# A gated four-layer network on eight cores: three of its layers issue the same instructions in new orders on TensorE, VectorE and ScalarE

## The chip, the cores and the metric

The kernel runs on the eight cores of one Trainium2 chip (cores 0 to 3 on one die, 4 to 7 on the other). The time of a run is that of its slowest core, in microseconds of the device. A batch holds four sequences, and two cores work on each. On a core five engines run their own instruction streams and meet at semaphores: TensorE (PE, matrix products; PEld are its weight loads), VectorE (DVE), ScalarE (ACT), GpSimd (POOL) and SyncE (SP, which starts the transfers).

## The reference

A sequence has 512 tokens of 128 values. Each of the four layers takes the same form: the input is normalized, goes through an attention and through a feed-forward part, and the one gates the other.

```python
for L in (0, 1, 2, 3):
    xn = layernorm(x)
    x = x + attention[L](xn) * silu(ffn[L](xn))

# L0 attention: 16 heads of 64 share one key and value head; keys and queries
#   are l2-normalized; 2 null keys stand ahead; causal behind a prefix of 64
# L0 ffn: sigmoid router, best 2 of 8 experts (128 -> 512 -> 128, gelu) and a shared one
# L1 attention: 16 heads of 64, biased, causal
# L1 ffn: softmax router, best 2 of 8 experts silu(a) * b (128 -> 2*128 -> 128) and a shared one
# L2: two Mamba scans, forward and backward, and six layers of local attention
# L3 attention: 16 heads of 8, causal
# L3 ffn: softmax router, best 2 of 8 experts (128 -> 256 -> 128, gelu)
probs = softmax(q @ k.T / scale + causal); heads = probs @ v
h = gelu(x @ w1[e]); acc = acc + weight[e] * (h @ w2[e])
```

The feed-forward parts compute every expert for every token and weigh the results, with a weight of zero for those that the router did not choose.

## The kernel before, in words

Each layer is a stage with a program of its own for each engine: a normalization, the layer and an update x + s * gate. Within the first, second and fourth layer, attention and experts run interleaved. Attention is cut into units. In the first layer a unit is 16 queries with all their heads (32 units, 66 to 514 keys), in the second a pair of heads and a tile of 128 queries (32 units, 128 to 512 keys), in the fourth 64 queries and 4 of the 16 heads, for the half of the sequence that the core owns (the two cores of a sequence share the fourth layer's queries). Each unit has two halves (h = 0, 1). The class Attention holds the steps of unit n:

- scores(n) on TensorE (L231, with a mask product at L226 ahead of it or at L238 behind it) waits until the exponentials have read the scores of unit n-2 out of the same banks;
- maxima(n) on VectorE (L245), exps(n) on ScalarE (L261, two exponentials, one for each half; the table of Exp is loaded at L64 if another one is in);
- inverse_sums(n) on VectorE (L268) and, in the first and second layer, scale(n) on GpSimd (L274);
- turn(n, h) on TensorE (L301, with L299 for a fifth block of keys) transposes the probabilities of one half; the copy out of the accumulator is made by VectorE for h = 0 and by ScalarE for h = 1 (L312, L314, both under the name copy_turned);
- pv(n) on TensorE (L331 in the first two layers, L338 in the fourth), the product with the values, waits for both copies and for the collect of unit n-1;
- collect(n) on ScalarE (L777, L1145, L2495) takes the result out. In the fourth layer VectorE divides first (divide, L351) and TensorE turns the result (turn_out, L2490). In the first two layers an output product (OutProduct, L693) follows after each tile of 128 queries.

The class Mixture holds the experts. In the first and fourth layer hidden(i) (L557) is one 128-wide part of an expert's hidden layer (four parts to an expert and nine experts in the first layer, two parts and eight experts in the fourth). VectorE copies each part out (copy_hidden, L570, L572) and the next hidden(i+1) waits for that copy, as there is one bank. After the last part of an expert ScalarE computes gelu over the whole expert (L581) behind a load of the Gelu table, then TensorE's outputs(i) (L592) multiplies by the second weights, and VectorE adds the result (add_up, L599, L604). outputs(i) waits also for the copies of the hidden parts up to i+3. In the second layer an expert is hidden_half(e, 0), silu on ScalarE (L644), hidden_half(e, 1) (both products L635), gate_values on VectorE (L651) and gated_outputs (L658).

What sets the order of the work is written out by hand. Each engine's program of such a layer ends in a loop over slots, and slot(m) calls the steps of that engine in a fixed order, each with an offset of its own, such as turn(m - 6, 0) or hidden(m - 1); a step whose index does not exist does nothing. In the second layer an expert's steps come in every third slot. Engines run these streams in order, so the offsets and the order within a slot decide what stands ahead of a waiting instruction. The slots of GpSimd and SyncE do not appear: GpSimd simply runs scale(n) for n = 0, 1, 2 and so on. In the fourth layer the keys go out to memory and come back in another layout before scores(0) can begin (l_kT by DMA), and in the code TensorE's wait for it stands at scores(0) alone (kT_loaded).

## Time and profile before

| | us |
|---|---|
| median of 3 runs | 1174.79 |
| lowest and highest of the 3 | 1174.66, 1178.08 |
| the profiled execution's own time | 1174.14 |
| its span, core 1, the slowest | 1172.3 |
| spans of the eight cores | 1159.5 to 1172.3 |
| TensorE busy | 958.5 (82%) |
| VectorE busy | 749.1 (64%) |
| ScalarE busy | 697.1 (59%) |
| GpSimd busy | 360.0 (31%) |

The profiled execution's time is 1.84 us longer than its span, the part before the first and behind the last instruction that the trace holds. By their lines the stages stand in the trace of core 1 at about these times: the first layer up to 212 us, the second to 380, the third to 1040, the fourth to the end. TensorE's granted clock is shown as a share of full speed: 1.00 is 2.4 GHz and 0.50 is 1.2 GHz. In the forty slices of the page TensorE is at nine tenths and more in the middle of the first layer and through most of the third, and low where stages meet. Times in the rows further down are microseconds from the start of the span, on core 1.

### The profile page before, as it was taken

Reading aid. Unit: us, or ns where it says so; the run is one execution under the profiler, and the core shown is the slowest. Engines: PE = TensorE matmul, PEld = TensorE weight load, DVE = VectorE, ACT = ScalarE, POOL = GpSimd, SP = SyncE. Lnnn points to the kernel's source line nnn. Section 1 sums busy time; section 2 is a strip of 40 time slices with the busy share of each in tenths; the row PEclk is TensorE's granted clock in tenths of the full one; section 3 lists DMA queues with packets and bytes.
Section 4 is the critical chain, followed back from the end, with each engine's and each line's share of the span. In section 5 each row is a group of like instructions: output and inputs, shape, how many; then the busy total and the mean of one; then the engine's idle time right before and its main releaser. Section 6 shows DMA issues by size and latency. Waiting matters only on the chain. (4 is left out here: it accounts for less than half of the span.)

```text
span 1172.3 us, 22787 instructions; the slowest of 8 cores (1159.5 to 1172.3 us)
## 1 busy us (share of the span) xinstructions
PE 958.5 (82%) x8091; PEld 671.5 (57%) x8091; DVE 749.1 (64%) x1566; ACT 697.1 (59%) x1939; POOL 360.0 (31%) x345
## 2 busy tenths in 40 slices
PE   3789998389997416799999999999999998635997
PEld 2356676245665103576767667666766667523776
DVE  3644553224564336888898988989898896223453
ACT  1456655137775223687777778777877876412674
POOL 1612231102333103454354454444444443110000
PEclk9999998688999566999999999999999998756998
DMA  4200000310000135452333353341452211024000
GB/s 115 103 1 2 1 1 2 93 61 1 1 2 1 32 82 136 102 136 71 84 104 103 82 123 75 74 142 46 101 143 65 63 52 29 1 63 148 1 2 5
DMA packets 36631, 71.76 MB, mean 61 GB/s; under 512 B 11152, under 2 KB 16552, under 8 KB 36520
## 3 DMA queue, kind: packets, MB, share of 16 engines
q1 hardware_dynamic: 36520, 70.31, 22.9%
q8 instruction: 66, 1.08, 0.4%
q14 instruction: 45, 0.37, 0.1%
HBM read 51.16 MB, written 1.05 MB: 45 GB/s over the span
## 5 line engine op out<-in xcount | busy, mean ns | idle before, releaser
L2359 ACT ACTIVATE l2f_p<-ps,l2f_negmax 128x96 f32<-128x96 f32 x384 | 125.9, 341 | 67.1 <-DVE l2f_negmax L2182 66.9
L1967 PE MATMUL ps<-l2f_wqkv,l2f_xsT 128*128 128x512 f32 x288 | 143.8, 623 | 11.3 <-DMA l2f_wqkv<-L_ffn_Wqkv_dram 9.9
L64 ACT ACT_TABLE_LOAD x110 | 141.1, 1283 | 4.4 <-PEq L37 2.5
L274 POOL TENSOR_TENSOR l_p<-l_p,l_rinv 128x256 f32<-128x256 f32 (+18 forms) x64 | 74.8, 1168 | 211.6 <-DVE l_rinv L268 211.6
L1860 POOL TENSOR_TENSOR l2f_cosd<-l2f_cosd,l2f_rn 128x1024 f32<-128x1024 f32 x48 | 91.6, 1909 | 151.0 <-DVE l2f_cosd L2175 151.0
L261 ACT ACTIVATE l_p<-ps,l_negmax 128x128 f32<-128x128 f32 (+27 forms) x160 | 79.5, 502 | 55.6 <-DVE l_negmax L245 54.5
L1902 POOL TENSOR_TENSOR l2f_p<-l2f_p,l2f_rinv 128x384 f32<-128x384 f32 x96 | 80.7, 840 | 68.1 <-DVE l2f_rinv L2190 68.1
L2000 PE MATMUL ps<-l2f_kT,l2f_qT 64*64 64x96 f32 x1536 | 85.6, 251 | 0.0
L1967 PEld LDWEIGHTS ps<-l2f_wqkv,l2f_xsT 128*128 128x128 f32 x288 | 50.4, 195 | 53.8 <-issue 37.2
L2000 PEld LDWEIGHTS ps<-l2f_kT,l2f_qT 64*64 64x64 f32 x1536 | 67.3, 134 | 23.3 <-issue 23.3
L2154 DVE TENSOR_TENSOR l2f_cosd<-ps,l2f_rot 128x1024 f32<-128x1024 f32 x48 | 58.0, 1207 | 33.9 <-ACT l2f_sq L2313 33.9
L2359 ACT ACTIVATION_READ_ACCUMULATOR l2f_p<-ps,l2f_negmax 128x1 f32 x384 | 78.9, 205 | 0.0
L245 DVE TENSOR_REDUCE l_negmax<-ps 128x2 f32<-128x256 f32 (+22 forms) x80 | 60.9, 761 | 24.6 <-PE ps L231 19.1
L2031 PEld LDWEIGHTS ps<-l2f_pT,l2f_vw 96*64 96x64 f32 x1536 | 53.5, 139 | 32.4 <-issue 14.0
L2031 PE MATMUL ps<-l2f_pT,l2f_vw 96*64 96x64 f32 x1536 | 66.6, 230 | 4.8 <-DVE l2f_pT L2199 3.4
L2199 DVE COPY l2f_pT<-ps 96x512 f32<-96x512 f32 x96 | 64.7, 674 | 0.9 <-PE ps L2011 0.9
L301 PE MATMUL ps<-ident,l_p 128*128 128x128 f32 x406 | 63.4, 281 | 0.7 <-POOL l_p L274 0.7
L301 PEld LDWEIGHTS ps<-ident,l_p 128*128 128x128 f32 x406 | 48.0, 145 | 27.4 <-issue 20.9
L1409 POOL TENSOR_TENSOR mamba_ysum<-mamba_ysum,mamba_dBx 128x512 f32<-128x512 f32 x32 | 40.5, 1266 | 72.8 <-DVE mamba_dBx L1401 72.8
L2011 PE MATMUL ps<-ident,l2f_p 128*96 128x128 f32 x384 | 59.7, 278 | 2.8 <-POOL l2f_p L1902 2.8
L312 ACT COPY l_pT<-ps 128x128 f32<-128x128 f32 (+3 forms) x80 | 34.7, 434 | 45.9 <-PE ps L301 45.3
L2182 DVE TENSOR_REDUCE l2f_negmax<-ps 128x4 f32<-128x384 f32 x96 | 52.8, 550 | 13.0 <-PE ps L2000 13.0
(260 smaller groups left out, 2150.8 us busy)
## 6 DMA issues: line engine op xcount, KB each, us to landing
mamba_rows<-mamba_low_rank SPq DMA_DIRECT2D x64, 256.0 KB, 5.8
l2f_wqkv<-L_ffn_Wqkv_dram SPq DMA_DIRECT2D x18, 512.0 KB, 7.7
l2f_vw<-l2f_vt SPq DMA_DIRECT2D x24, 384.0 KB, 4.9
l_w<-L_w_dram SPq DMA_DIRECT2D x10, 768.0 KB, 11.3
l2f_vw<-l2f_vt SPq DMA_DIRECT2D x24, 256.0 KB, 3.8
l2f_wo<-L_ffn_Wo_dram SPq DMA_DIRECT2D x6, 512.0 KB
l2f_vw<-l2f_vt SPq DMA_DIRECT2D x18, 128.0 KB, 2.3
l2f_w<-L_ffn_W_dram SPq DMA_DIRECT2D x6, 344.0 KB
```

The source lines that it names most:

```text
L64: self.nc.scalar.preload_act_table_set(name)
L245: self.nc.vector.tensor_reduce(self.negmax[:, n], self.score_banks(n), AX_X, ALU.max, negate=True).then_inc(self.negmax_ready, 1)
L261: ins = self.nc.scalar.activation(self.p[:, n % self.bufs, h, 0:nk], s[:, h], ACT.Exp, bias=self.negmax[:, n, h:h + 1], accum_out=self.row ...
L274: self.nc.gpsimd.tensor_tensor(self.p[:, n % self.bufs, :, 0:nk], self.p[:, n % self.bufs, :, 0:nk], self.rinv[:, n].unsqueeze(2).broadcas ...
L301: ins = self.nc.tensor.transpose(self.g.ps[:, self.TURN_BANK + h, c * P:(c + 1) * P], self.p[:, n % self.bufs, h, c * P:(c + 1) * P], self ...
L1860: nc.gpsimd.tensor_tensor(heads, heads, rn[:, k].unsqueeze(2).broadcast_to([P, HEADS, DH]), ALU.mult).then_inc(rotated[k], 1)
L1902: nc.gpsimd.tensor_tensor(p[:, i % 2], p[:, i % 2], rinv[:, s, cols].unsqueeze(2).broadcast_to([P, QUAD, KW]), ALU.mult).then_inc(scaled, 1)
L1967: ins = nc.tensor.matmul(g.ps[:, 2 * (k % 2) + hf], xsT[:, WINDOW + t * P:WINDOW + (t + 1) * P], wqkv[:, d % SLOTS, k * HD + hf * 512:k * ...
L2000: ins = nc.tensor.matmul(out[rows, c * KW:(c + 1) * KW], qT[rows, pair, t % 2, j * QB:(j + 1) * QB], kT[rows, pair, w * QB:w * QB + KW], s ...
L2031: ins = nc.tensor.matmul(g.ps[hf * DH:(hf + 1) * DH, 6, c * QB:(c + 1) * QB], vw[:, (QBS * t + j) % (2 * QBS), col:col + DH], pT[:, i % 2, ...
L2199: nc.vector.tensor_copy(pT[:, i % 2].rearrange("p c q -> p (c q)"), g.ps[0:KW, 5]).then_inc(pT_copied, 1)
L2359: ins = nc.scalar.activation(p[:, i % 2, c], g.ps[:, 4, c * KW:(c + 1) * KW], ACT.Exp, bias=negmax[:, s, col:col + 1], accum_out=rowsum[:, ...
```

## The change

The slots of TensorE, VectorE and ScalarE in the first, second and fourth layer get other offsets and another order within the slot. No step is added or removed, each engine issues the same instructions as before (110 table loads in both), and the order within GpSimd and SyncE is as before. The loops run over a longer range, as the offsets are larger; ScalarE's step for the second half is renamed copy_second.

```diff
 # first layer, TensorE
             def slot(m):
-                turn(m - 6, 0)
-                turn(m - 6, 1)
-                turn_weights(m + 1)
-                turn_queries(m - 4)
-                query_product(m + 2)
-                outputs(m - 4)
-                out_product(m - 7)
-                bias_product(m - 5)
-                scores(m - 3)
-                pv(m - 6)
-                hidden(m - 1)
-                turn_keys(m)
+                turn_weights(m + 7)
+                outputs(m + 2)
+                pv(m)
+                turn(m + 1, 0)
+                turn(m + 1, 1)
+                out_product(m)
+                query_product(m + 9)
+                turn_keys(m + 4)
+                hidden(m + 5)
+                bias_product(m + 3)
+                turn_queries(m + 3)
+                scores(m + 4)
-            for m in range(-16, M + 8):
+            for m in range(-26, M + 24):
                 slot(m)
 # first layer, ScalarE
-                squares(m + 3)
-                copy_keys(m)
+                copy_second(m - 8)
+                gelu(m - 5)
+                copy_keys(m + 4)
                 collect(m - 8)
-                copy_queries(m - 2)
-                copy_turned(m - 7)
-                gelu(m - 4)
-                exps(m - 4)
+                exps(m - 5)
+                copy_queries(m + 3)
+                squares(m + 10)
 # second layer, TensorE
                 hidden(m + 2, 1)
-                outputs(m + 1)
-                pv(m + 4)
-                scores(m + 8)
+                hidden(m + 3, 0)
                 turn(m + 6, 1)
-                turn(m + 6, 0)
                 out_product(m + 4)
-                hidden(m + 4, 0)
+                scores(m + 10)
+                pv(m + 5)
+                turn(m + 7, 0)
+                outputs(m + 2)
 # second layer, ScalarE
-                exps(m - 15)
-                silu(m - 19)
-                collect(m - 18)
-                copy_turned(m - 16)
+                collect(m - 19)
+                exps(m - 14)
+                silu(m - 20)
+                copy_second(m - 17)
 # fourth layer, TensorE
-                hidden(m + 3, 0)
+                turn(m, 1)
+                turn_out(m - 1)
+                hidden(m + 4, 1)
                 scores(m + 2)
-                turn_out(m - 1)
-                hidden(m + 3, 1)
-                outputs(m + 2)
+                outputs(m + 3)
+                pv(m)
+                hidden(m + 5, 0)
                 turn(m + 1, 0)
-                pv(m)
-                turn(m + 1, 1)
 # fourth layer, ScalarE
+                copy_second(m - 12)
                 collect(m - 13)
-                gelu(m - 9)
-                exps(m - 10)
-                copy_turned(m - 11)
+                exps(m - 11)
+                gelu(m - 8)
...
```

VectorE's slots in the same layers are changed in the same way. In the first layer they run now copy_s, copy_hidden, maxima, add_up, inverse_sums, copy_turned; in the second inverse_sums, copy_turned, add_up, copy_s, gate_values, maxima; in the fourth add_up, divide, copy_hidden, copy_turned, copy_hidden, inverse_sums, maxima.

On TensorE in the first layer's loop the difference of the two streams repeats from slot to slot. Here is the piece around the outputs of one expert (l_kT and l_qT are keys and queries, l_p the probabilities, l_pT their transposes, l_w and l_h the weights and hidden values of an expert; a row with x2 stands for two matmuls):

```order
 L231 MATMUL ps<-l_kT,l_qT 128x130 x2
 L238 MATMUL ps<-l_later,l_spread 128x16 x2
 L331 MATMUL ps<-l_pT,l_v 64x128 x2
-L557 MATMUL ps<-xnT,l_w 128x512
-L301 MATMUL ps<-ident,l_p 128x128 x2
+L301 MATMUL ps<-ident,l_p 128x128 x2
+L557 MATMUL ps<-xnT,l_w 128x512
+L231 MATMUL ps<-l_kT,l_qT 128x146 x2
+L238 MATMUL ps<-l_later,l_spread 128x16 x2
 L592 MATMUL ps<-l_w,l_h 128x128 x16
-L231 MATMUL ps<-l_kT,l_qT 128x146 x2
-L238 MATMUL ps<-l_later,l_spread 128x16 x2
```

The hidden product L557, which stood ahead of the transposes L301 in every slot, stands behind them, between them and the next scores L231. Where an expert's outputs L592 come, the scores L231 have moved from behind them to ahead of them.

On TensorE at the head of the second layer's loop, before (l_w is an expert's weight; L226 is the mask, L635 the first hidden product of the first expert):

```order
L226 MATMUL ps<-causal,identb 128x128 x2
L231 MATMUL ps<-l_kT,l_qT 128x128 x2
L301 MATMUL ps<-ident,l_p 128x128 x2
L226 MATMUL ps<-causal,identb 128x128 x2
L231 MATMUL ps<-l_kT,l_qT 128x128 x2
L301 MATMUL ps<-ident,l_p 128x128 x2
L331 MATMUL ps<-l_pT,l_v 64x128 x2
L226 MATMUL ps<-causal,identb 128x128 x2
L231 MATMUL ps<-l_kT,l_qT 128x128 x2
L301 MATMUL ps<-ident,l_p 128x128 x2
L635 MATMUL ps<-xnT,l_w 128x512
```

And at the same place after the change:

```order
L301 MATMUL ps<-ident,l_p 128x128 x2
L226 MATMUL ps<-causal,identb 128x128 x2
L231 MATMUL ps<-l_kT,l_qT 128x128 x2
L331 MATMUL ps<-l_pT,l_v 64x128 x2
L301 MATMUL ps<-ident,l_p 128x128 x2
L226 MATMUL ps<-causal,identb 128x128 x2
L231 MATMUL ps<-l_kT,l_qT 128x128 x2
L331 MATMUL ps<-l_pT,l_v 64x128 x2
L301 MATMUL ps<-ident,l_p 128x128
L635 MATMUL ps<-xnT,l_w 128x512
```

Five scores (units 0 to 4) stood ahead of the first L635 from the beginning of the loop, and now there are seven (units 0 to 6), with two value products L331 ahead of it in place of one.

On TensorE at the head of the fourth layer's loop, before (l_kT are the keys that come back by DMA; l_qz the queries):

```order
L557 MATMUL ps<-l_xT,l_w 128x256 x3
L231 MATMUL ps<-l_kT,l_qz 128x64 x2
L238 MATMUL ps<-l_later,l_spread 128x64 x2
L557 MATMUL ps<-l_xT,l_w 128x256 x2
L231 MATMUL ps<-l_kT,l_qz 128x64 x2
L238 MATMUL ps<-l_later,l_spread 128x64 x2
L557 MATMUL ps<-l_xT,l_w 128x256
L592 MATMUL ps<-l_w,l_h 128x128 x8
```

And after the change:

```order
L557 MATMUL ps<-l_xT,l_w 128x256 x6
L231 MATMUL ps<-l_kT,l_qz 128x64 x2
L238 MATMUL ps<-l_later,l_spread 128x64 x2
L592 MATMUL ps<-l_w,l_h 128x128 x8
L557 MATMUL ps<-l_xT,l_w 128x256 x2
```

Three hidden products L557 stood ahead of the first scores L231, and now six; the first expert's outputs L592 follow the first scores at once, where before another three hidden products and the second scores stood between.

## Rows read from the trace of the kernel before

**Rows 1.** Table by stretches: start:end, us, busy (count) by engine, granted clock, DMA share, GB/s.

```profile
core 1: us, PE busy (x) PEld busy (x) DVE busy (x) ACT busy (x) POOL busy (x), PEclk, DMA share, GB/s
45.00:185.00 140.00, 129.83 (x986) 88.83 (x985) 72.28 (x163) 86.17 (x210) 38.87 (x33) 1.00 0.00 1
260.00:366.00 106.00, 103.33 (x840) 67.57 (x841) 57.54 (x141) 79.90 (x208) 37.66 (x31) 0.95 0.01 1
263.00:268.00 5.00, 5.00 (x27) 3.19 (x28) 2.11 (x9) 3.02 (x15) 2.25 (x4) 0.50 0.00 0
...
366.00:377.00 11.00, 9.07 (x103) 7.47 (x100) 3.21 (x6) 5.98 (x13) 2.43 (x2) 1.00 0.00 0
1078.00:1088.00 10.00, 8.87 (x36) 6.28 (x36) 1.83 (x6) 3.74 (x10) 0.00 (x0) 0.50 0.00 0
```

**Rows 2.** TensorE's waits, 45 to 210 us: line, releaser, sum, times, longest.

```profile
PE ps L331 <- DVE l_pT L312: 3.2, 7, 0.7
PE ps L592 <- ACT l_h L581: 3.1, 4, 1.0
PE ps L557 <- DVE gate L604: 1.6, 4, 0.7
...
PE ps L592 <- DVE l_h L570: 0.8, 2, 0.5
```

**Rows 3.** TensorE's timeline, first layer: start, length, operation, [idle time before <-releaser].

```profile
75.43 3.84 PE L592 MATMUL ps<-l_w,l_h 128*128 128x128 f32 x32 [1.04 <-ACT l_h L581]
...
80.58 1.10 PE L557 MATMUL ps<-xnT,l_w 128*128 128x512 f32 x2 [0.48 <-DVE gate L604]
81.51 0.38 PE L301 MATMUL ps<-ident,l_p 128*128 128x128 f32 x2
81.82 0.55 PE L231 MATMUL ps<-l_kT,l_qT 64*128 64x162 f32 x4
...
82.72 0.44 PE L331 MATMUL ps<-l_pT,l_v 128*64 128x128 f32 x4 [0.34 <-DVE l_pT L312]
```

**Rows 4.** ScalarE's timeline ahead of that L592.

```profile
70.48 0.36 ACT L261 ACTIVATE l_p<-ps,l_negmax 128x114 f32<-128x114 f32 x1 [0.86 <-DVE l_negmax L245]
...
72.17 1.28 ACT L64 ACT_TABLE_LOAD   x1
73.47 1.91 ACT L581 ACTIVATE l_h<-l_h 128x2048 f32<-128x2048 f32 x1
```

**Rows 5.** TensorE's timeline at the end of the first layer's loop.

```profile
188.75 1.09 PE L331 MATMUL ps<-l_pT,l_v 128*64 128x128 f32 x16
...
191.06 1.04 PE L301 MATMUL ps<-ident,l_p 128*128 128x128 f32 x8
...
193.84 1.13 PE L557 MATMUL ps<-xnT,l_w 128*128 128x512 f32 x2
...
196.70 0.30 PE L299 MATMUL ps<-ident,l_p 128*128 128x128 f32 x1 [1.18 <-DVE l_pT L314]
...
198.32 2.40 PE L331 MATMUL ps<-l_pT,l_v 128*64 128x128 f32 x20 [0.89 <-issue]
...
204.66 3.94 PE L592 MATMUL ps<-l_w,l_h 128*128 128x128 f32 x32
```

**Rows 6.** ScalarE's timeline at the end of the first layer.

```profile
202.34 1.91 ACT L581 ACTIVATE l_h<-l_h 128x2048 f32<-128x2048 f32 x1
```

**Rows 7.** TensorE's timeline, the first hidden product of the second layer.

```profile
267.98 1.92 PE L635 MATMUL ps<-xnT,l_w 128*128 128x512 f32 x2
```

**Rows 8.** TensorE's timeline, fourth layer.

```profile
1068.94 1.22 PE L557 MATMUL ps<-l_xT,l_w 128*128 128x256 f32 x2 [0.52 <-DVE l_h L572]
1077.91 0.69 PE L231 MATMUL ps<-l_kT,l_qz 32*128 32x64 f32 x4 [7.75 <-DMA l_kT<-k_turn]
...
1083.98 3.75 PE L592 MATMUL ps<-l_w,l_h 128*128 128x128 f32 x16 [0.61 <-DVE l_h L572]
...
1093.88 2.02 PE L592 MATMUL ps<-l_w,l_h 128*128 128x128 f32 x16 [0.61 <-DVE l_h L572]
...
1161.18 3.59 PE L338 MATMUL ps<-l_v,l_pT 128*128 128x32 f32 x16 [0.59 <-ACT s L2495]
```

More of the change, by code:

```diff
@@ L1033, in slot @@
             def slot(m):
-                inverse_sums(m - 3)
-                normalize(m + 5)
-                add_up(m - 3)
-                maxima(m - 2)
-                end_route(m + 10)
-                normalize_keys(m + 7)
-                sum_squares(m + 8)
-                copy_bias(m - 4)
-                copy_hidden(m)
-                copy_turned(m - 4)
-                copy_weights(m + 6)
-                copy_s(m - 5)
-            for m in range(-16, M + 8):
+                copy_s(m + 2)
+                normalize_keys(m + 5)
+                copy_hidden(m + 7)
+                sum_squares(m + 9)
+                maxima(m + 6)
+                copy_weights(m + 7)
+                add_up(m + 5)
+                copy_bias(m + 5)
+                inverse_sums(m + 5)
+                end_route(m + 15)
+                normalize(m + 7)
+                copy_turned(m + 4)
+            for m in range(-26, M + 24):
                 slot(m)
@@ L1086, in exps, with copy_second @@
                 at.exps(act, n)
[L1088 removed]
+            def copy_second(n):
                 at.copy_turned(act, nc.scalar.copy, n, 1)
@@ L1098, in slot @@
             def slot(m):
[L1099 to L1100 removed]
+                copy_second(m - 8)
+                gelu(m - 5)
+                copy_keys(m + 4)
                 collect(m - 8)
[L1102 to L1107 removed]
+                exps(m - 5)
+                copy_queries(m + 3)
+                squares(m + 10)
+            for m in range(-26, M + 24):
                 slot(m)
@@ L1221, in slot @@
                 hidden(m + 2, 1)
-                outputs(m + 1)
-                pv(m + 4)
-                scores(m + 8)
+                hidden(m + 3, 0)
                 turn(m + 6, 1)
-                turn(m + 6, 0)
                 out_product(m + 4)
-                hidden(m + 4, 0)
-            for m in range(-10, M + 19):
+                scores(m + 10)
+                pv(m + 5)
+                turn(m + 7, 0)
+                outputs(m + 2)
+            for m in range(-26, M + 24):
                 slot(m)
@@ L1270, in slot @@
             def slot(m):
+                inverse_sums(m + 10)
+                copy_turned(m + 8)
+                add_up(m + 3)
+                copy_s(m + 6)
                 gate_values(m + 4)
-                add_up(m + 3)
-                inverse_sums(m + 9)
-                maxima(m + 10)
-                copy_turned(m + 8)
-                copy_s(m + 6)
-            for m in range(-10, M + 19):
+                maxima(m + 12)
+            for m in range(-26, M + 24):
                 slot(m)
@@ L1307, in slot @@
             def slot(m):
-                exps(m - 15)
-                silu(m - 19)
-                collect(m - 18)
-                copy_turned(m - 16)
-            for m in range(-10, M + 19):
+                collect(m - 19)
+                exps(m - 14)
+                silu(m - 20)
+                copy_second(m - 17)
+            for m in range(-26, M + 24):
                 slot(m)
@@ L2628, in slot @@
             def slot(m):
-                copy_turned(m)
-                divide(m - 1)
+                add_up(m + 1)
+                divide(m - 2)
                 copy_hidden(m + 3, 0)
-                inverse_sums(m)
+                copy_turned(m - 1)
                 copy_hidden(m + 3, 1)
-                maxima(m + 2)
-                add_up(m + 2)
-            for m in range(-3, M + 13):
+                inverse_sums(m - 1)
+                maxima(m + 1)
+            for m in range(-26, M + 24):
                 slot(m)
@@ L2661, in slot @@
             def slot(m):
+                copy_second(m - 12)
                 collect(m - 13)
-                gelu(m - 9)
-                exps(m - 10)
-                copy_turned(m - 11)
-            for m in range(-3, M + 13):
+                exps(m - 11)
+                gelu(m - 8)
+            for m in range(-26, M + 24):
                 slot(m)
```

8 lines of the change are left out of this document (3 added, 5 removed).

## The prediction, made before the changed kernel had been run

> **What bounds the kernel now.** I read the page's slices first, then TensorE's waits, then its timeline stage by stage, then ScalarE's and VectorE's timelines where TensorE waits for them. In the first layer's loop (45 to 185 us) TensorE is busy 129.83 of 140 us at full clock; in the second layer's, 103.33 of 106 [rows 1]. So these loops are bound by TensorE, and a new order can win back only what it idles: about 10 us in the first layer and under 3 in the second, plus the start and end of each loop. In the first layer the idle time is made of short waits that repeat [rows 2]: the value product L331 (pv) for VectorE's copy of the transposed probabilities, the expert outputs L592 for ScalarE's Gelu or for VectorE's copy of a hidden step, the hidden product L557 (h) for VectorE's add. In the fourth layer the loop cannot begin before a DMA has landed (7.75 us of waiting), runs at half clock behind it (0.50 granted, 1.2 of 2.4 GHz), and then waits 0.61 us ahead of each L592 [rows 1, 8].
>
> I call t the transposes L301, s the scores L231 with their mask, X(n) the step for unit or hidden index n.
>
> **First layer, loop.** The old order on TensorE reads pv(n), h, t(n+1), s, pv(n+1); the new one pv(n), t(n+1), h, s, pv(n+1): h has moved between a transpose and its pv. Lengths from the starts in [rows 3]: h 0.93, t 0.31, s 0.5, pv 0.4.
> - pv. Six waits of 0.66, 0.42, 0.41, 0.39, 0.34 and 0.23 us, 2.45 of the 3.2 in [rows 2] (the other 0.72 is in the tail). The copies are through about 0.9 us after t (81.82 to 82.72 [rows 3]); now h and s, 1.4 us, lie between, which covers them. ScalarE's copy now stands behind a pair of exponentials (0.71 us for two [rows 4]) and a collect, which leaves about 0.1 us to spare in the shortest slots. I take +2.45, bounds 1.5 and 2.5.
> - Outputs for Gelu. 3.1 and 0.8 us now [rows 2]. The new order gives L592(i) one more slot after the transposes that precede Gelu on ScalarE. For i=7 ScalarE has, from the end of pv(3): collect 0.35, exponentials 0.7, copy 0.3, table load 1.3, Gelu 1.9 [rows 4] and 0.1 for a semaphore, 4.65 us; TensorE has t, h, s, pv, t, h, s, 4.0 us. It waits 0.7 where it waited 1.04 [rows 3]. For i=3, at the start, I get 0.9 and for i=11 0.2; after that the TensorE pieces have outgrown the chain (5.1 against 5.0 at i=15). Sum 1.8 against 3.9: +2.1, bounds 1.0 and 3.5.
> - h for the add. From the end of L592 to the next h always takes 1.3 us (79.27 to 80.58 [rows 3]). Now s and pv cover some of it, then pv and t, which are shorter: waits of 0.65, 0.65, 0.2 and 0.2 at the four experts where this is not hidden, against 1.3 at the same places of the 1.6 in [rows 2] (the rest stays in the tail): -0.4.
>
> The loop gives 2.45 + 2.1 - 0.4 = **4.15**. Its start I put at 0 (-1 to +1): the query products, keys and router are reordered, but both orders wait for the same chain of squares, GpSimd power and normalization, and the bias product merely changes sides with a query transpose.
>
> **First layer, tail.** Behind expert 7's L592, pv(29) begins at 188.75 and pv(31) 9.6 us later, at 198.32 [rows 5]. The work ahead of both is the same in both orders. From the one to the other the new order has, in lengths of [rows 5] less the tenth by which records overlap, pv(29) 1.03, t(30) 1.0, h 1.0, pv(30) 1.03 with its copies covered by h, 0.35 for collect, t(31,0) 0.55, the 1.18 us wait for VectorE's copy [rows 5], t(31,1) 0.6, h 1.0, which covers ScalarE's copy: 7.75. So pv(31) is **1.85** earlier. Behind it nothing changes: Gelu of the last expert stands in both orders behind ScalarE's collect of pv(31) and ends at 204.25 [rows 6], and only then the last L592 begins, at 204.66 [rows 5]. The tail runs at half clock (20 matmuls of pv(31) in 2.40 us [rows 5]); if it keeps full clock now it gains 1 more, if the last L592 (3.94) falls to half clock it loses up to 3.8. Bounds -2 and +3.
>
> **Second layer.** t comes one to two slots later behind s and pv one later. The waits sum to 2.7 us up to 366 and 1.9 after it [rows 1], 4.6. I went through the new order slot by slot in the same way: about 0.2 at each of nine experts for SiLU (exponentials, load and SiLU on ScalarE against one slot of TensorE), 0.65 at the start and 1.3 at the end, 3.7: +0.9. Against it stands the clock. From 263 to 268 TensorE is busy all the time and yet at half clock; it rose only behind the first hidden product, L635, 1.92 us long at 267.98 [rows 7]; the mean of 0.95 from 260 to 366 [rows 1] leaves some 10 us at half clock and 1.00 behind that. In the new order two scores, one pv and one transpose more stand ahead of that L635, 17 matmuls as the profile counts them; at 5.00/27 us each [rows 1] they take 3.1 us, of which half is lost: -1.6 (0 if the clock rises anyway, -3.6 if it rises two slots later still). Sum **-0.7**, bounds -4 and +1.2.
>
> The Trainium skill ("TensorE: Matmul & The Clock Gate", section "What's actually happening") says that the throttled clock is the default and that activity releases it. By that rule alone a busy TensorE would rise as early as before and the -1.6 would be 0; the trace agrees for the fourth layer, where the rise follows L592, but not for 263 to 268, so I keep the -1.6.
>
> **Fourth layer.**
> - Start. The DMA chain of the keys is not touched. Three more hidden steps (1.22 and 0.52 of wait each [rows 8], 5.2 us) now run inside its 7.75 us, and so does the first Gelu. Behind the landing come s(0), at once the first L592, then the loop. The second L592 stands at 1093.88 now. In the new order it comes at 1088.1 if the clock rises at the end of the first L592, as it did before (the first L592 at 1083.98 takes 3.75, the second 2.02 [rows 8]), and at 1089.9 if, as now, it is still at half at 1088 [rows 1]; 1.9 us of work that stood ahead of it (s(3), t(1), pv(0) and a small product) is then still to do. Gain 3.9 or 2.1; I take +3.2.
> - Loop. Six waits of 0.61 [rows 8], 3.65, are covered by s, which now lies between h and L592. h behind L592 needs 1.0 us for the add and is covered by pv alone (0.37, later 0.8 and more): 0.6, 0.6, 0.2, 0.2 less the 0.2 it has now, -1.4. Net +2.25, bounds 1 and 3.5.
> - Tail. pv(14) and pv(15) now directly follow their transposes: each waits 0.87 for ScalarE's copy and collect, against 0.4 and 0.59: -0.75. The last pv runs at half clock now (3.59 [rows 8]); if the fall comes one pv earlier, another -1.8.
>
> Sum **+4.7**, bounds 0 and 7.5.
>
> **Sum.** 4.15 + 1.85 - 0.7 + 4.7 = 10.0 us. The profiled execution took 1174.14 us (span 1172.3 and 1.84 around it), 0.65 under the median of 1174.79. So 1164.1 against the one and 1164.8 against the other; I say **1165**.
>
> **Rivals.**
> - *ScalarE becomes the bound of the second layer (slower).* It is the fullest there behind TensorE (79.90 of 106 us [rows 1]), and exponentials and collect now alternate so that each can wait for a pv. If at each of the nine experts a pair of exponentials and the table load (0.71 + 1.28 [rows 4]) come to stand ahead of L635's SiLU, that is 9 x 2.0 = 18 us: 1183. It decides from about 1.1 us at each expert, where it eats the 10. Against it: the old loop idles 0.3 us per expert in all, and one slot still lies between the two hidden halves. Chance 0.07.
> - *The waits only change places.* The loops are full, and a slot that loses its pv wait reaches the Gelu or the add earlier. Then the first layer keeps only half of the 4.15; its tail falls to half clock in the middle of the last L592, which costs half of 3.8 and eats the 1.85; and the fourth layer keeps only its start at 2.1: 1174.8 - 2.1 - 2.1 + 0.7 = 1171.3, at the edge of what can be told. Chance 0.17.
> - *The clock goes the good way in all three places.* First tail at full clock (2.85), no later rise in the second layer (0.9), a rise right behind the first L592 in the fourth (3.9): 1174.8 - 4.15 - 2.85 - 0.9 - 3.9 - 2.25 + 0.75 = 1161.5. Chance 0.18. The rule of the skill's section above, that activity releases the throttle, would give this one; the trace bears it out only in part, as said there.
> - My forecast, 0.58.
>
> **Range and chances.** 0.3% is 3.5 us, about what a measurement of this kernel can tell from no change. The forecast's own range is 1160 to 1171; the good clock with the upper bounds of the loops reaches to about 1157, and the moved waits, with one more place lost, to 1174: 1157 to 1174. Faster than 1171.3 are the forecast, the good clock and a quarter of the moved waits, 0.80; slower 0.07; the rest, 0.13, makes no difference.
>
> **What would show it.** In TensorE's waits of the first layer: L331 for L312 down to the tail's, L592 for L581 under 2 us, L557 for the add at 1.5 to 2. pv(31) 1.8 us nearer to the L592 before it. In the second layer the clock back at full 3 to 4 us later after the first scores, and L635's wait for SiLU still under 2 us in sum. In the fourth, six hidden steps before the first scores, no 0.61 us waits, the second L592 about 10 us after the landing. It is wrong if the first layer's loop does not shorten by 3 us, if a new wait of over 1 us stands at each expert of the second layer, or if half clock lasts past 275 us there.

## The result, and the profile after

The changed kernel takes 1163.44 us (median of 4 runs, 1161.68 to 1164.87), against 1174.72 us before (4 runs); the ratio is 0.9898 with a 95% interval of 0.9874 to 0.9921. That is 11.3 us less; the prediction said 1165. In some executions of any kernel the cores of one die run some per cent longer at a lower granted clock, so here and below medians are over all runs of a kernel and ratios over the undisturbed ones alone. The sum came out near, and two of its four terms did not: the second layer, forecast at -0.7, gained 4.1, and the fourth, forecast at +4.7, lost about 1.

The changed kernel's profiled execution took 1163.22 us; its span is 1161.4 us on core 3. I read core 1 (span 1159.2 us) below, beside core 1 of before. Here are tables by stretches, first of before (columns as in [rows 1]). The four rows are the first layer's loop from the first scores, its end, the second layer from the first scores to the last product, and the fourth layer likewise.

```profile
51.00:185.00 134.00, 124.87 (x961) 86.02 (x961) 68.98 (x157) 82.55 (x205) 32.87 (x32) 1.00 0.00 1
185.00:208.60 23.60, 20.16 (x154) 17.38 (x154) 4.93 (x12) 9.63 (x16) 1.90 (x1) 0.86 0.00 1
260.08:376.77 116.69, 112.37 (x940) 75.05 (x940) 60.57 (x144) 85.88 (x221) 40.09 (x32) 0.96 0.00 1
1077.91:1165.77 87.86, 81.02 (x554) 62.35 (x554) 41.67 (x125) 53.66 (x118) 0.00 (x0) 0.91 0.00 1
```

The same four after the change:

```profile
50.70:180.60 129.90, 123.88 (x962) 82.81 (x961) 71.11 (x157) 83.46 (x208) 34.01 (x32) 1.00 0.00 1
180.60:201.00 20.40, 17.25 (x154) 14.36 (x154) 4.57 (x11) 8.42 (x14) 1.90 (x1) 1.00 0.01 2
252.20:364.80 112.60, 110.05 (x940) 78.08 (x940) 60.94 (x144) 84.78 (x221) 40.09 (x32) 0.94 0.01 1
1063.13:1152.60 89.47, 84.89 (x548) 66.65 (x548) 42.84 (x122) 51.28 (x116) 0.00 (x0) 0.86 0.00 1
```

Read them in pairs: length, TensorE's busy time with its count, and the granted clock near the end of the row. In the first layer the loop is 4.1 us shorter and its end 3.2. In the second the stretch is 4.1 us shorter for the same 940 matmuls, and 2.3 of this is busy time, although the clock stood at half for longer (mean 0.94 against 0.96). In the fourth the idle time fell from 6.8 to 4.6 us, and the busy time rose by 3.9 with six matmuls fewer: the mean clock is 0.86 where it was 0.91.

TensorE's waits in the first layer after the change, 50.7 to 201.2 us (before: [rows 2]):

```profile
PE ps L592 <- ACT l_h L581: 2.8, 3, 1.2
PE ps L592 <- DVE l_h L570: 1.7, 4, 0.9
PE ps L557 <- DVE gate L604: 1.3, 2, 0.7
```

The line of L331 for L312, 3.2 us in seven waits before, is gone altogether. L592's wait for Gelu has become little less (3.1 before), and its wait for VectorE's copy has grown (0.8 before). At the end of that layer (before: [rows 5]):

```profile
184.32 1.09 PE L331 MATMUL ps<-l_pT,l_v 128*64 128x128 f32 x16
...
190.65 0.30 PE L299 MATMUL ps<-ident,l_p 128*128 128x128 f32 x1 [1.07 <-DVE l_pT L314]
...
191.22 1.02 PE L557 MATMUL ps<-xnT,l_w 128*128 128x512 f32 x2
192.28 1.31 PE L331 MATMUL ps<-l_pT,l_v 128*64 128x128 f32 x20
...
197.17 3.84 PE L592 MATMUL ps<-l_w,l_h 128*128 128x128 f32 x32 [1.17 <-ACT l_h L581]
```

From pv(29) to pv(31) it is 7.96 us where it was 9.57, and pv(31) takes 1.31 us, at full clock, where core 1 had 2.40 at half before the change.

The fourth layer on core 1 after the change (before: [rows 8]):

```profile
1063.13 0.69 PE L231 MATMUL ps<-l_kT,l_qz 32*128 32x64 f32 x4 [4.61 <-DMA l_kT<-k_turn]
...
1063.81 3.78 PE L592 MATMUL ps<-l_w,l_h 128*128 128x128 f32 x16
...
1074.40 3.68 PE L592 MATMUL ps<-l_w,l_h 128*128 128x128 f32 x16
...
1131.27 2.05 PE L592 MATMUL ps<-l_w,l_h 128*128 128x128 f32 x16
...
1137.18 1.97 PE L338 MATMUL ps<-l_v,l_pT 128*128 128x32 f32 x16
1138.99 1.68 PE L301 MATMUL ps<-ident,l_p 128*128 128x128 f32 x8
...
1141.66 3.59 PE L338 MATMUL ps<-l_v,l_pT 128*128 128x32 f32 x16 [0.64 <-ACT s L2495]
...
1148.01 3.59 PE L338 MATMUL ps<-l_v,l_pT 128*128 128x32 f32 x16 [0.64 <-ACT s L2495]
```

The second L592 comes 11.3 us behind the landing of the keys (16.0 before), as wanted. But behind the last L592 (1131.27) the clock falls, about 1139, and the last two pv take 3.59 us each; before, only the last one did. Core 6 is the one core on which it did not fall:

```profile
1120.44 2.05 PE L592 MATMUL ps<-l_w,l_h 128*128 128x128 f32 x16
...
1130.22 1.94 PE L338 MATMUL ps<-l_v,l_pT 128*128 128x32 f32 x16 [0.77 <-ACT s L2495]
...
1134.07 1.94 PE L338 MATMUL ps<-l_v,l_pT 128*128 128x32 f32 x16 [0.77 <-ACT s L2495]
```

There the same pv take 1.94 us; the fourth layer takes 81.3 us from its first scores on core 6 and 89.2 to 90.7 on the other seven. All cores issue the same order, so the order alone does not decide the fall: in e3, e7, e8 and e9 below, which have this order too, one to three cores of eight keep full clock to the end as well.

A correction to the text ahead of the prediction: the fourth layer's experts have four hidden parts (512 values, 128 -> 512 -> 128), not two, so an expert's outputs come in every second slot; and outputs(i) waits, by the code, for the copies of the hidden parts up to i+2. No row depends on either.

### The profile page after: what moved, and what is told of

Its sections match the earlier page's. It is cut to its first block and busy times, and to the rows that moved or that the text cites. A ratio compares the mean times of both kernels' runs of the same rounds, so it can differ in the third digit from the quotient of the medians.

```text
span 1161.4 us, 22787 instructions; the slowest of 8 cores (1143.4 to 1161.4 us)
## 1 busy us (share of the span) xinstructions
PE 957.9 (82%) x8091; PEld 673.1 (58%) x8091; DVE 753.8 (65%) x1566; ACT 695.8 (60%) x1939; POOL 359.8 (31%) x345
## 5 line engine op out<-in xcount | busy, mean ns | idle before, releaser
L1967 PE MATMUL ps<-l2f_wqkv,l2f_xsT 128*128 128x512 f32 x288 | 143.7, 623 | 12.3 <-DMA l2f_wqkv<-L_ffn_Wqkv_dram 10.3
L1860 POOL TENSOR_TENSOR l2f_cosd<-l2f_cosd,l2f_rn 128x1024 f32<-128x1024 f32 x48 | 91.6, 1909 | 151.6 <-DVE l2f_cosd L2175 151.6
L301 PE MATMUL ps<-ident,l_p 128*128 128x128 f32 x406 | 68.4, 290 | 0.0
L2165 DVE TENSOR_TENSOR l2f_swp<-ps,l2f_rot 128x512 f32<-128x512 f32 x96 | 60.8, 674 | 0.0
L2175 DVE TENSOR_TENSOR l2f_cosd<-l2f_cosd,l2f_swp 128x1024 f32<-128x1024 f32 x48 | 58.7, 1223 | 2.5
```

The lines of the kernel that those rows point to most:

```text
L301: ins = self.nc.tensor.transpose(self.g.ps[:, self.TURN_BANK + h, c * P:(c + 1) * P], self.p[:, n % self.bufs, h, c * P:(c + 1) * P], self ...
L1860: nc.gpsimd.tensor_tensor(heads, heads, rn[:, k].unsqueeze(2).broadcast_to([P, HEADS, DH]), ALU.mult).then_inc(rotated[k], 1)
L1967: ins = nc.tensor.matmul(g.ps[:, 2 * (k % 2) + hf], xsT[:, WINDOW + t * P:WINDOW + (t + 1) * P], wqkv[:, d % SLOTS, k * HD + hf * 512:k * ...
```

## The experiments

The experiments set two theories of the terms against each other. Theory A takes them from the two traces: first layer about 6.5, second 4.1, fourth nothing or a loss, because its clock falls earlier at the end. Theory B keeps the prediction's terms and puts the rest down to scatter. The table gives medians over the eight cores of each profiled execution, worked out from TensorE's timelines: the stretch from a layer's first scores to the last of its products, and in the fourth layer also from the first scores to the second L592 and from the end of the last L592 to the end.

| kernel | median us | ratio to before (95%) | first | second | fourth | to 2nd L592 | behind last L592 |
|---|---|---|---|---|---|---|---|
| before | 1174.72 | | 156.7 | 116.9 | 88.1 | 16.2 | 10.9 |
| after | 1163.44 | 0.9898 (0.9874 to 0.9921) | 150.3 | 112.8 | 89.4 | 11.2 | 19.5 |
| e1 | 1166.82 | 0.9932 (0.9904 to 0.9960) | 150.3 | 116.9 | 86.9 | 15.8 | 10.0 |
| e2 | 1169.88 | 0.9968 (0.9947 to 0.9988) | 156.4 | 112.7 | 86.0 | 15.7 | 10.0 |
| e3 | 1176.07 | 1.0021 (0.9987 to 1.0054) | 156.4 | 116.9 | 90.2 | 12.0 | 19.3 |
| e4 | 1162.14 | 0.9895 (0.9851 to 0.9939) | 150.3 | 112.6 | 85.9 | 15.7 | 10.0 |
| e5 | 1169.45 | 0.9958 (0.9942 to 0.9973) | 157.3 | 113.5 | 86.0 | 15.7 | 10.1 |
| e6 | 1165.62 | 0.9946 (0.9907 to 0.9986) | 150.3 | 112.7 | 86.5 | 14.1 | 10.4 |
| e7 | 1162.40 | 0.9913 (0.9888 to 0.9938) | 150.3 | 109.3 | 87.3 | 11.0 | 16.5 |
| e8 | 1161.09 | 0.9884 (0.9860 to 0.9908) | 150.3 | 112.7 | 85.0 | 8.2 | 19.3 |
| e9 | 1162.80 | 0.9905 (0.9870 to 0.9940) | 150.3 | 110.2 | 87.6 | 9.4 | 18.1 |
| e10 | 1158.87 | 0.9885 (0.9852 to 0.9917) | 150.3 | 109.4 | 85.5 | 15.1 | 10.1 |
| e11 | 1159.20 | 0.9891 (0.9855 to 0.9927) | 150.3 | 110.3 | 83.8 | 12.3 | 11.6 |
| e12 | 1178.25 | 1.0041 (1.0020 to 1.0062) | 150.3 | 110.2 | 103.4 | 8.2 | 37.8 |

The total is that of the slowest core, and between the layers lie stretches that scatter from core to core (the wait for the keys, and the third layer), so a layer's own stretch tells more than the total. The ratios are taken against the runs of before on the same chip (medians 1174.92 us beside e1 to e4, 1175.32 beside e5 to e8, 1173.72 beside e9 to e12).

**One layer at a time: e1, e2, e3, e4.** Each takes the slots of the named layers from the changed kernel and the others from before (e1 the first, e2 the second, e3 the fourth, e4 the first and second). For e1:

```diff
 # first layer, all three engines as in the change
-                turn(m - 6, 0)
+                turn_weights(m + 7)
...
 # second and fourth layer as before
```

> Only the first layer has the new orders. Theory A (the terms are those read from the two traces of before and after): the first layer's loop gives 4 us, its end 2 to 3, its beginning 0 to 1, so 6.5 us less than before, 1168; the second layer's loop takes 117 us from its first scores to its last product, as before. Theory B (the terms are those of the prediction, and the layers' other differences are scatter between runs): 6.0 less, 1169. The two differ here by less than can be told; the run is there for the sum of the parts.

> Only the second layer has the new orders. Theory A: 4.1 us less than before, 1170.6, with the loop at 112.6 to 113 us where it had 117, although the clock rises 2.5 to 4 us later after the first scores. Theory B (the prediction's term): 0.7 us more, 1175.4, the loop at 117 to 118.

> Only the fourth layer has the new orders. Theory A: nothing gained, 0 to 1 us more than before, 1174.7 to 1175.7, because TensorE's clock falls to 0.50 some 13 us ahead of the end, where before it fell about 5 us ahead. Theory B (the prediction's term): 4.7 less, 1170.

> The first and second layer have the new orders, the fourth the old one. Theory A: 10.6 to 11 us less than before, 1164, that is no slower than with all three layers changed (1163.4). Theory B: 6.0 - 0.7 = 5.3 less, 1169.4.

Measured: 1166.82, 1169.88, 1176.07 and 1162.14 us, that is 8.1 and 5.0 less, 1.1 more (its interval holds 1), and 12.8 less. B falls for the second and fourth layer: e2 would have been 1175.4 and e3 1170. For the first the totals can't tell A from B; its stretch is 6.4 us shorter (156.7 to 150.3). The fourth layer's new order brings nothing: e4, without it, is no slower than the changed kernel, and in the table its stretch is 90.2 with the new order alone and 85.9 with the old one in e4. How much it loses stays loose, as profiled executions with the same order differ: the old one has 85.9 to 88.1 (before, e1, e2, e4, e5), the new one 87.3 to 90.2 (after, e3, e7).

**What the second layer won: e5.** The kernel before with one swap in TensorE's slot of the second layer:

```diff
                 hidden(m + 2, 1)
                 outputs(m + 1)
-                pv(m + 4)
                 scores(m + 8)
+                pv(m + 4)
                 turn(m + 6, 1)
```

> The kernel before with one swap: in the second layer TensorE's slot runs scores ahead of pv. Theory A (a pv that directly follows the expert products L635 or L658 or a transpose starts about 0.1 us later than the record before it would allow, and one that follows scores 0.02 later, and that is what the new order wins there): the 32 pv then follow scores, some 2.3 us less TensorE busy time between the first scores and the last product, 112.4 to about 110, and 114.5 instead of 117 for the stretch, 1172.5. Theory B (the second layer's gain comes from its waits, which are not touched by this swap, 3.9 us of idle time before and 2.2 after the change): busy time stays at 112, the time at 1174.8 or more.

Measured: 1169.45 us, 0.9958 (0.9942 to 0.9973), that is 5.9 us less than the runs of before beside it, where theory A had 2.3; what is read here is the stretch. TensorE's stretch in the second layer, core 1:

```profile
260.42:373.78 113.36, 109.24 (x940) 76.81 (x940) 61.26 (x144) 85.98 (x221) 40.09 (x32) 0.96 0.01 1
```

Beside the row of before: the same 940 matmuls, the same mean clock, idle time 4.1 against 4.3, but 109.24 us busy against 112.37. Three microseconds went without a wait going. Where they sat is seen from start to start. TensorE's timeline of before:

```profile
339.62 1.02 PE L635 MATMUL ps<-xnT,l_w 128*128 128x512 f32 x2
340.58 0.88 PE L331 MATMUL ps<-l_pT,l_v 128*64 128x128 f32 x12
...
349.65 1.06 PE L658 MATMUL ps<-l_w,l_h 128*128 128x128 f32 x8
350.64 1.09 PE L331 MATMUL ps<-l_pT,l_v 128*64 128x128 f32 x16
```

And of e5:

```profile
341.60 1.02 PE L635 MATMUL ps<-xnT,l_w 128*128 128x512 f32 x2
342.46 0.28 PE L226 MATMUL ps<-causal,identb 128*128 128x128 bf16 x2
...
347.25 1.06 PE L658 MATMUL ps<-l_w,l_h 128*128 128x128 f32 x8
348.15 0.28 PE L226 MATMUL ps<-causal,identb 128*128 128x128 bf16 x2
```

L635 takes 0.96 us until the next group starts when that is pv and 0.86 when it is the mask; L658 takes 0.99 and 0.90. The idle time in brackets shows none of it, and the durations of the records are alike (1.02, 1.06). Over the loop's later part (from 290 us on) L635 ahead of L331 took 0.988 us on average in before and ahead of L226 0.886 in e5 (12 times each). L231 ahead of L331 takes 0.90 in e5, as it did ahead of L301 before. So in this layer a pv costs about 0.1 us when it stands behind a product with a full 128x128 weight, and next to nothing behind the scores. The other pairs of neighbours take the same time in both kernels to within 0.02 us. Eighteen L635 and nine L658 make 2.6 of the 3.1 us. Theory A holds, and by more than expected (the stretch is 113.5 us in the median, expected 114.5). Why a pv starts later there these runs don't show; its weight is half as wide (128*64 in its rows), the scores' is half as tall (64*128).

**The clock at the head of the second layer: e7.** The changed kernel with two products that nobody reads:

```diff
+            def fill(n, cols=512):
+                for _ in range(n):
+                    nc.tensor.matmul(g.ps[:, 4, 0:cols], g.ident[:], g.xnT[:, 0:cols], start=True, stop=True)
...
             mix.turn_weights(pe, mix.bank)
+            fill(1)
             mix.bias_product(pe, mix.bank)
+            fill(1)
```

> The changed kernel with two extra 128x512 products, whose result nobody reads, in TensorE's two waits ahead of the second layer's first scores (0.93 and 0.79 us). Theory A (half clock there follows from the gaps ahead of the loop): the clock stays at 1.00 into the loop, and of the 12 to 14 us at 0.50 most goes, 4 to 6 us less than the changed kernel: 1158 to 1160. Theory B (it follows from the small products at the head of the loop itself, and rises only with L635): the fall comes a little later, the rise at the same place, 0 to 1 us less: 1163.

Measured: 1162.40 us; the second layer takes 109.3 us on five cores and 111.1 to 111.3 on three, where the changed kernel has 112.5 to 112.9. On the five the clock stays at 1.00 into the loop; on the three it falls some 4 us behind the first scores, for 6.8 us. The clock after the change on core 1, and in e7 on core 1 over the like stretch:

```profile
252.00:264.00 12.00, 11.49 (x59) 7.08 (x60) 4.50 (x18) 6.62 (x34) 3.67 (x6) 0.50 0.00 0
264.00:268.00 4.00, 4.00 (x27) 2.18 (x25) 1.34 (x4) 3.68 (x6) 0.61 (x1) 0.82 0.00 0
```

```profile
250.00:270.00 20.00, 18.22 (x142) 11.57 (x141) 10.00 (x34) 14.08 (x55) 5.94 (x9) 1.00 0.00 1
```

TensorE is busy 11.49 of 12 us at half clock in the one, and the same products run at 1.00 throughout in the other, so on this core and four others what ran ahead of the loop decided it: there theory A of the mechanism holds. The other three come nearer to theory B's picture, a later fall, though they too gain some 1.6 us. The Trainium skill ("TensorE: Matmul & The Clock Gate", section "What's actually happening") says that half clock is the default state and that activity releases it; the trace agrees as far as that two products placed in waits kept the release on five of eight cores. The row above shows besides that TensorE, busy 11.49 of 12 us, stayed at 0.50 through them. The gain is 3.5 us for some 13 us at half clock, less than half of them. On core 1 the busy time in the stretch fell by 4.7 us, and TensorE waited 1.4 us longer for ScalarE (0.73 us at the third scores in e7, 0.3 after the change). In the total only 1.0 us shows, inside the intervals: theory A's 1158 to 1160 was missed.

**The clock in the fourth layer: e8, e6, e12.** e8 puts such products into the wait for the keys of the changed kernel:

```diff
+            FILL = {0: 512, 1: 128, 2: 128, 3: 128, 4: 128, 5: 1024}
+
             def hidden(m, c):
                 mix.hidden(pe, 2 * m + c)
+                cols = FILL.get(2 * m + c, 0)
+                for k in range((cols + 511) // 512):
+                    n = min(cols, 512)
+                    nc.tensor.matmul(g.ps[:, 5, 0:n], g.ident[:], g.xnT[:, 0:n], start=True, stop=True)
```

> The changed kernel with extra products, whose result nobody reads, in TensorE's gaps between the fourth layer's first six hidden parts and behind the sixth (128 columns in the short gaps, 512 in the first, two of 512 behind the sixth). Theory A (the half-clock stretch behind the landing of the keys, some 13 us, follows from the idle wait ahead of it): the clock is at 1.00 at or soon behind the first scores, the second L592 comes 3 to 5 us earlier after them than the 10.6 to 12.6 of the changed kernel, and the time is 3 to 5 us less, 1159, if the extra products delay no core's first scores. Theory B (only the expert products raise it): the second L592 at 11 us as now, and 0 to 4 us more for the extra products, 1163 to 1167.

Measured: 1161.09 us. The second L592 comes 8.2 us behind the first scores on the median core (11.2 after the change); core 3:

```profile
1062.00 0.44 PE L231 MATMUL ps<-l_kT,l_qz 32*128 32x64 f32 x4
...
1062.39 2.05 PE L592 MATMUL ps<-l_w,l_h 128*128 128x128 f32 x16
...
1070.24 2.02 PE L592 MATMUL ps<-l_w,l_h 128*128 128x128 f32 x16 [0.16 <-DVE l_h L572]
```

The first L592 runs at full clock (2.05 against 3.78). That is theory A, on five cores of eight. On two others the clock fell again some 6 us behind the first scores (the second L592 at 9.3 and 9.4 us). Core 1, where the keys landed later and 2.45 us of idle wait still stood ahead of them, had half clock up to the second L592 again (12.5 us). The end was as after the change: 19.3 us behind the last L592. The total is 2.4 us less than after the change, and their intervals overlap.

e6 moves the experts of the fourth layer one slot later on all three engines; TensorE's lines:

```diff
-                hidden(m + 4, 1)
+                hidden(m + 3, 1)
...
-                outputs(m + 3)
+                outputs(m + 2)
...
-                hidden(m + 5, 0)
+                hidden(m + 4, 0)
```

> The changed kernel with the fourth layer's experts (hidden parts, their copies, gelu, outputs and the adds) one slot later, so that the last L592 stands about 5 us nearer to the end. Theory A (the clock falls because the stretch behind the last L592 holds only small products): the half-clock stretch at the end is about 4 to 5 us shorter and the end 2 to 2.5 us earlier, against at most 1 us lost at the layer's start: 1162. Theory B (the fall is set by how long full clock has lasted, about 62 us on most cores): the half-clock stretch does not move and the time stays at 1163.4 or goes up by the start's loss.

Measured: 1165.62 us, 0.9946 (0.9907 to 0.9986). The stretch behind the last L592 is 10.4 to 13.2 us on all cores (19.5 after the change) and the layer's 86.5 on the median core (89.4). Core 3:

```profile
1137.45 2.05 PE L592 MATMUL ps<-l_w,l_h 128*128 128x128 f32 x16
...
1143.11 2.04 PE L338 MATMUL ps<-l_v,l_pT 128*128 128x32 f32 x16 [0.77 <-ACT s L2495]
...
1147.91 3.59 PE L338 MATMUL ps<-l_v,l_pT 128*128 128x32 f32 x16 [0.65 <-ACT s L2495]
```

One pv runs at half clock instead of two. On six cores the fall comes 5 to 10 us behind the last L592's end, as it came about 6 us behind it on seven cores after the change, so there it moves with the last expert products, which is theory A. Theory B falls: full clock had lasted 54.6 to 75 us when it fell, not 62. But on cores 0 and 6 the clock fell some 7 us ahead of that end, so that the last L592 itself ran at half (3.59 us), and was back at its end. So the fall is not tied to the last expert products alone. The total did not follow: with fewer hidden parts ahead of the keys these two cores stayed at half clock until some 19.5 us behind the landing and took 91.6 and 91.7 us.

e12 is e8 and e7 together with one more product of 512 columns ahead of each of the last three pv:

```diff
             def pv(n):
+                if n == 13:
+                    pe.wait_ge(mix.added, mix.E * mix.tiles)
+                if n >= 13:
+                    nc.tensor.matmul(g.ps[:, 7], g.ident[:], g.xnT[:], start=True, stop=True)
                 at.pv(pe, n)
```

> As the run with the extra products in both places, with one more extra product of 512 columns ahead of each of the fourth layer's last three pv, behind a wait for the last add of the experts, which is long past. Theory A (the clock falls because only transposes and products of 32 columns run behind the last L592): the fall goes or comes later, the last L592's end to the last product takes 15 to 17 us where it takes 19.3, at up to 1.5 us of extra products, first scores to end 81 to 83. Theory B (the fall is not a matter of what runs there): the fall stays and the extra products at half clock add 3 to 5 us, 88 to 90.

Measured: 1178.25 us, but the edit did more than meant: it issued the product for slots behind the last unit too, 24 of them. Core 3:

```profile
1122.23 2.05 PE L592 MATMUL ps<-l_w,l_h 128*128 128x128 f32 x16
...
1133.00 1.87 PE L338 MATMUL ps<-l_v,l_pT 128*128 128x32 f32 x16
...
1136.90 1.87 PE L338 MATMUL ps<-l_v,l_pT 128*128 128x32 f32 x16
1139.34 0.30 PE L2496 MATMUL ps<-l_o,l_pick_query 128*32 128x64 f32 x2 [0.58 <-DVE l_o L356]
1139.57 20.87 PE L2572 MATMUL ps<-xnT,ident 128*128 128x512 f32 x48
```

Up to 1139.64 the run can be read: no pv at half clock, 15.4 us from the end of the last L592, extra products included (19.1 to 19.6 after the change on seven cores), and the 20.87 us behind it are the surplus. So it is on all eight cores: the clock stayed at 1.00 up to the last product that counts, where in e9, the same kernel without these three products, it fell on six. In the surplus behind it fell on five cores, for 3.4 us. Theory A holds for the mechanism; the total says nothing.

**Both fills: e9, e10, e11.** e9 is e7 and e8 together; e10 the same with the fourth layer in its old order; e11 with the experts one slot later.

```diff
 # e10: fourth layer's slots as before, and
+            FILL = {0: (512,), 1: (128,), 2: (512, 512, 512, 512)}
 # e11: slots as in e6, and
+            FILL = {0: (512,), 1: (128,), 2: (128,), 3: (512, 512, 512)}
```

> The changed kernel with the extra products of both earlier runs, ahead of the second layer's loop and in the fourth layer's wait for the keys. Theory A (the two half-clock stretches are independent and their cost adds): the second layer's loop at 109.3 to 111.3 us, the fourth from first scores to end at 85, as each was alone, and 1163.4 - 2 to 3.5 - 2 to 4.4 = 1156 to 1159. Theory B (what is saved ahead of the slowest core's end is taken back by the wait for the keys): 1161 to 1163, no better than one of them alone.

> As the run with the extra products in both places, but with the fourth layer in its old order (three hidden parts ahead of the first scores, four extra products of 512 columns behind them). Theory A (the new order of the fourth layer loses at the end by the clock what it gains in the loop): first scores to end 81 to 83 us where the new order has 85, and a time 1 to 3 us below that of the run with the new order. Theory B (with the clock up at the start the new order is the better one): 83 to 86, and the same time or more.

> As the run with the extra products in both places, with the new order of the fourth layer but its experts one slot later (four hidden parts ahead of the first scores, three extra products of 512 columns behind them). Theory A (later expert products keep the clock up to nearer the end): first scores to end 79 to 82 us, the shortest of the three, 1154 to 1157. Theory B (the fall at the end follows the time since the rise, so it comes at about 72 us after the first scores here too): 84 to 86.

Measured: 1162.80, 1158.87 and 1159.20 us. In e9 the second layer kept its gain (109.3 or 111.2), the fourth took 87.6 on the median core: on three cores the clock fell once more before the keys landed, on two others some 6 us behind, and at the end it fell on six of eight. That is theory B's total. e10 is 3.9 us below e9, in the direction of theory A, though their intervals overlap; its fourth layer took 85.5, not 81 to 83, as on seven cores the clock fell again between 1 us ahead of the first scores and 4 us behind them. e11's was the shortest of the three as expected, at 83.8 instead of 79 to 82. None is shown to be faster than the changed kernel: their intervals overlap with its 0.9874 to 0.9921. On two cores of e9 and one of e10 the clock stayed up nearly throughout; e9, core 2, and e10, core 2:

```profile
1053.96:1133.90 79.94, 74.70 (x548) 57.96 (x548) 42.77 (x122) 51.21 (x117) 0.00 (x0) 1.00 0.00 1
```

```profile
1059.67:1143.07 83.40, 76.22 (x555) 58.83 (x554) 41.71 (x125) 53.53 (x118) 0.00 (x0) 0.98 0.00 1
```

A mean of 0.98 means half clock for some 3.3 of the 83.4 us, which costs about half of that. So with the clock equal the new order of the fourth layer is worth 3.5 - 1.7, some 2 us (an estimate from one core each). On the other cores the half clock at the end, 19.1 to 19.6 us behind the last L592 where core 6 has 14.4, takes it away.

## Why the prediction was right or wrong, point by point

- **First layer, loop: right in sum, wrong inside.** 4.1 us measured, 4.15 forecast. The pv term held: all six waits went (2.45). The Gelu term failed: L592's waits in the loop went from 3.9 to 3.4 us, a gain of 0.5 instead of 2.1. Its wait for Gelu fell by 1.4 (3.1 to 1.7), and its wait for VectorE's copy rose by 0.9 (0.8 to 1.7). At the second expert L592 waits 0.83 (0.7 forecast); further on L592 came to wait for VectorE's copy of the hidden part just ahead of it, 0.94 us at the last one of the loop, where no scores are left to stand between. The add, forecast at -0.4, cost nothing (1.3 us in the loop before and after). The missing microsecond came from busy time, 124.87 to 123.88 us for the same work, which the prediction did not have. Starts show part of it: eight transposes take 0.93 us until the next group starts when that is h, and 0.97 when it is the scores, and the new order puts h there in 22 slots, some 0.8 us (an estimate).
- **First layer, end: right.** 1.6 us between pv(29) and pv(31) (1.85 forecast). Behind pv(31) another 1.6 on core 1 (10.28 to 8.73 us), where the clock stayed full (a mean of 0.67 before): the prediction had allowed 1 for that in its bounds. The layer takes 150.3 us on every core, where four of eight had 157.0 or more before.
- **First layer, start:** at the median core the first scores come 0.8 us earlier (51.6 to 50.8), inside the bounds of the zero; in both kernels the cores differ by more than that.
- **Second layer: the sign was wrong.** The two terms that were forecast came about as said: the waits 4.3 to 2.6 us (+1.7, forecast +0.9) and the clock, which rises about 3 us later behind the first scores (the first L635 at 10.4 us behind them instead of 7.5 on the median core; forecast -1.6). The term that failed is one that was not there: each instruction was priced at its own length, whatever stands ahead of it. e5 shows 3.1 us of busy time from the neighbour of pv alone. Worked out from core 1, the busy time fell by 2.3 us although half clock lasted 3.4 us longer, which costs about 1.7, so some 4 us are to be explained at equal clock (an estimate); about 1 of them stays open. The rival in which ScalarE becomes the bound did not occur: L635 waits 1.3 us for SiLU in all (1.5 before).
- **Fourth layer: start and loop right, the end wrong.** The second L592 comes 4.7 us earlier behind the landing, less the 1.9 us of work that moved behind it: 2.8, between the bounds 2.1 and 3.9. The clock did not rise for good at the first L592, though: on core 1 it was up from 4.5 to 7.9 us behind the landing and down again to 14.7, so that the second L592 ran at half (3.68 us). The waits of 0.61 us are gone (4.3 us in seven), and h waits about 1.2 us more for the add (forecast 1.4). The term that failed is the tail. It priced two waits (-0.75) and, as the worst, one more pv at half clock (-1.8). In fact the last L592 stands one slot further from the end; the clock falls about 6 us behind its end on seven cores, and what is left, 13.3 us on core 1, runs at half. From the last L592 to the end it is 19.3 us there against 14.4 on core 6, so the fall costs 4.9 us. Of that the prediction's rows had the hint (the last pv at 3.59 us [rows 8]), but it did not ask what moving the experts forward leaves at the end. e6, where the last L592 stands later, and e12, where larger products stand among the last pv, show that it is this.
- **The sum** is near by luck: +4.8 in the second layer and about -6 in the fourth cancel. By the medians of the table the three layers give 6.4 + 4.1 - 1.3 = 9.2 us and the earlier first scores 0.8; the other 1.3 of the 11.3 lie in stretches that the change does not touch and that scatter.
- **What was said to show it:** the waits of L592 for Gelu stayed above 2 us (2.8 with the tail), against the forecast, and L557's for the add came to 1.3, not 1.5 to 2. The second L592 came 11.3 us behind the landing, said to be about 10. The first layer's loop shortened by over 3 us, no new wait of 1 us stands at each expert, and half clock ended before 275 us in the second layer, as forecast.

## What to carry to other kernels

Reordering a full engine changes more than its waits: what stands ahead of a matmul changes its start-to-start time, so read steps between starts, not only durations and idle times, and price each pair of neighbours that a new order makes. When work is moved forward to fill a start, ask what is then left at the end, and whether the engine still holds its clock there. Last, test a sum of several terms layer by layer: one that agrees in total can hide two errors of opposite sign.

## What the runs showed of the hardware that was not expected

- In the second layer a pv with a 128*64 weight costs TensorE about 0.1 us more behind a product with a 128*128 weight than behind the scores (L635 to the next start 0.988 against 0.886 us), shown neither as idle time nor in a record's length.
- The clock can be at half while TensorE is busy: it was busy 11.49 of 12 us at 0.50 at the head of the second layer, and it fell to 0.50 at the end of the fourth about 1139, with no idle time shown between the records at 1137.18 and 1138.99.
- Two products of 512 columns in waits ahead of the second layer's loop kept full clock on five of eight cores and saved 3.5 us there (e7); one ahead of each of the last three pv of the fourth layer kept it on all eight up to the last product that counts (e12), at an end of 15.4 us where core 6, which never fell, has 14.4.
